# Softmax sums of a cross attention: four reciprocals of 128 columns against two block turns and one reciprocal of 16 columns

**Trace summary.** How to read it: one execution, slowest core, us unless ns; L and a number is a source line. 1 busy time by engine, 2 the same in 40 slices (tenths; PEclk the granted TensorE clock), 3 DMA queues, 4 the chain that set the end, 5 groups by cost and what they waited for, 6 DMA issues and landing times. The chain is left out here.

```text
span 3063.8 us, 53816 instructions
## 1 busy us (share of the span) xinstructions
PE 2815.1 (92%) x18280; PEld 1988.2 (65%) x18280; DVE 2197.7 (72%) x3383; ACT 1399.8 (46%) x2015; POOL 1597.7 (52%) x1053
## 2 busy tenths in 40 slices
PE   8999999969999999999999999999999969899996
PEld 6888888854654654554554554555455449899996
DVE  4555555558688688778778778778778774488886
ACT  3222222245544554554554554554554532366665
POOL 3222222217547547546546646645645616477885
PEclk9999999989999999999999999999999989999998
DMA  9000000020010010010010010010010024388886
GB/s 268 16 16 15 16 15 16 15 62 1 1 36 1 1 36 1 1 36 1 1 36 1 1 36 1 1 36 1 1 36 1 1 83 156 125 221 224 230 236 183
DMA packets 135358, 165.76 MB, mean 54 GB/s; under 512 B 14992, under 2 KB 105360, under 8 KB 135056
## 3 DMA queue, kind: packets, MB, share of 16 engines
q1 hardware_dynamic: 110752, 132.72, 13.5%
q0 software_dynamic: 14304, 18.75, 3.5%
q10 hardware_dynamic: 10000, 10.38, 1.4%
HBM read 115.92 MB, written 45.90 MB: 53 GB/s over the span
## 5 line engine op out<-in xcount | busy, mean ns | idle before, releaser
L813 POOL TENSOR_SCALAR raw<-raw 128x1024 f32<-128x1024 f32 x416 | 683.2, 1642 | 157.2 <-ACT raw L1058 131.8
L1058 ACT ACTIVATE raw<-b_ps 128x1024 f32<-128x1024 f32 x416 | 410.7, 1021 | 331.6 <-PE b_ps L836 323.6
L950 PE MATMUL b_ps<-raw 128*64 128x512 f32 x1664 | 427.7, 615 | 51.9 <-POOL raw L813 51.2
L1206 DVE TENSOR_TENSOR b_acc<-b_acc,raw 128x1024 f32<-128x1024 f32 x304 | 419.6, 1380 | 68.7 <-POOL raw L813 56.8
L800 POOL TENSOR_TENSOR b_knat<-raw,b_knat 128x512 fp32r<-128x512 f32 x128 | 165.2, 1291 | 426.2 <-ACT b_knat L1014 426.2
L1666 PE MATMUL c_ps<-c_xT_l,c_w_h 128*128 128x256 f32 x1504 | 307.6, 288 | 0.5 <-DVEq L1908 0.5
L950 PEld LDWEIGHTS b_ps<-raw 128*64 128x64 f32 x1664 | 95.4, 135 | 276.7 <-POOL raw L813 162.8
L836 PE MATMUL b_ps<-b_QH,b_KT_h 64*128 64x512 f32 x1024 | 235.5, 456 | 24.1 <-ACT raw L1058 24.1
L836 PEld LDWEIGHTS b_ps<-b_QH,b_KT_h 64*128 64x128 f32 x1024 | 96.9, 185 | 238.9 <-issue 185.9
L1179 DVE RECIPROCAL b_r<-b_ps 128x128 f32<-128x128 f32 x256 | 238.5, 942 | 16.7 <-PE b_ps L856 16.7
L1666 PEld LDWEIGHTS c_ps<-c_xT_l,c_w_h 128*128 128x128 f32 x1504 | 245.6, 194 | 1.8 <-DVEq L1908 0.7
(11 more groups left out here) (265 smaller groups left out, 7358.8 us busy)
## 6 DMA issues: line engine op xcount, KB each, us to landing
c_raw<-in_L_ffn_W_dram SPq DMA_DIRECT2D x117, 512.0 KB, 5.8
xs<-zeros ACTq DMA_DIRECT2D x1, 10140.0 KB, 54.6
c_xg<-xs SPq DMA_DIRECT2D x39, 260.0 KB, 6.7
b_rows<-in_ctx_dram SPq DMA_DIRECT2D x9, 1024.0 KB, 6.0
a_xt<-in_x_dram SPq DMA_DIRECT2D x72, 64.0 KB, 2.2
b_rows<-x SPq DMA_DIRECT2D x9, 512.0 KB, 5.3
x<-a_x1t SPq DMA_DIRECT2D x64, 64.0 KB, 1.9
b_x<-x SPq DMA_DIRECT2D x8, 512.0 KB, 5.0
```

The costliest lines, as they stand in the source:

```text
L813: pool.tensor_scalar(pr, pr, HI, LO, ALU.min, ALU.max).then_inc(clipped, 1)
L950: mm = pe.matmul(bank(key)[hh * HD:(hh + 1) * HD, :], V[:, t, (2 * p + hh) * HD:(2 * p + hh + 1) * HD], place(unit(p, j, a))[:, hh * B:(hh ...
L1058: ins = act.activation(place(unit(p, j, a)), both(key), ACT.Exp, scale=SCALE)
L1206: dve.tensor_tensor(total, total, pr, ALU.add).then_inc(acc_ready, 1)
```

**Timings so far.**

| | us |
|---|---|
| median of 3 runs (lowest to highest) | 3085.69 (3082.78 to 3089.83) |
| profiled execution, its own time | 3065.52 |
| its span in the trace | 3063.8 |
| busy TensorE / VectorE / ScalarE / GpSimd | 2815.1 / 2197.7 / 1399.8 / 1597.7 |
| mean granted clock of TensorE | 0.976 |
| the reciprocals of L1179, 256 of 942 ns | 238.5 |
| the additions into `acc` of L1206 from `raw`, 304 of 1380 ns | 419.6 |

**Task.**

```python
q = (lat @ Wq).reshape(b, n, HEADS, DHEAD).transpose(0, 2, 1, 3)       # n = 512
kv = ctx @ Wkv                                                         # ctx: 1024 rows
k, v = jnp.split(kv, 2, axis=-1)
...
k = apply_rope(k, cos[None, None], sin[None, None])
attn = jnp.einsum('bhnd,bhsd->bhns', q, k) * DHEAD ** (-0.5)
attn = jnp.clip(attn, -11.0, 11.0)
attn = jax.nn.softmax(attn, axis=-1)
out = jnp.einsum('bhns,bhsd->bhnd', attn, v)
...
return out @ Wo + bo
```

**Patch.** The bank with the sums is turned in blocks of 32x32 into `r`. In each turned block a row holds one sum 32 times, so one column of each of the 16 blocks is enough: those 128x16 values are inverted into the new tile `rc`. A second turn reads each of them 32 times and writes the 128x512 inverses to `r`. The three instructions stand at three of the four places where the reciprocals stood; the second and the third wait for the one before. The bank is free after the first turn.

```diff
+        rc = sb("b_rc", [P, B // 32])
...
-                LINKS = 2 * CT + 2
+                LINKS = 2 * CT + 2 + 2 * (2 * PG)
...
-                            ins = dve.reciprocal(r[:, a * P:(a + 1) * P], bank(key)[:, a * P:(a + 1) * P])
-                            if a == 3:
-                                drain(key, ins)
+                                drain(key, dve.transpose(r[:, :], bank(key)))
+                            elif a == 1:
+                                wait_drained(dve, key, b)
+                                link(dve.reciprocal(rc[:, :], r[:, :].rearrange("p (n c) -> p n c", c=32)[:, :, 0]), b)
+                            elif a == 2:
+                                link(dve.transpose(r[:, :].rearrange("p (n c) -> p n c", c=32),
+                                                   rc[:, :].unsqueeze(2).broadcast_to([P, B // 32, 32])), b)
 
                         def o_scaled(p):
-                            wait_drained(dve, ("sum", g, p), b)
...
-                                    if p and at in ((1, 0), (2, 0), (2, 1), (3, 0)):
-                                        inverse(p - 1, ((1, 0), (2, 0), (2, 1), (3, 0)).index(at))
+                                    if p and at in ((1, 0), (2, 0), (2, 1)):
+                                        inverse(p - 1, ((1, 0), (2, 0), (2, 1)).index(at))
...
-                        for a in range(4):
+                        for a in range(3):
                             inverse(PG - 1, a)
```

**Forecast.** TensorE was taken to set the pace, but VectorE at the end of each first half; first halves 8 x (2.3 + 2.9) = 42 us plus second halves 2 us gave 44 us less, 3,042 us, range 3,018 to 3,074.

**Outcome.** Faster: a run takes 0.55% less time than it did.

The changed kernel takes 3061.99 us in the median of 5 runs (3056.77 to 3069.87), the kernel before 3082.78 (3071.54 to 3089.83): a ratio of 0.9945, with 0.9922 to 0.9967 as its 95% interval, so 10 to 24 us less. Timed again beside the same kernel before, it took 3067.88 for 3079.27 us, 0.9954 (0.9937 to 0.9972). The medians differ by 20.8 and 11.4 us; the two ratios stand for 17 and 14 us. It is faster, by about a quarter to a half of what was forecast.

A forecast was written before the change was run, and what follows sets the result against it.

The forecast's parts named there:

- What VectorE is freed of: In each of 64 pairs, 1.9 us of turns, small reciprocal and waits replace 3.8 us of reciprocals, gaining VectorE 1.9 us.
- That this moves the last addition by 2.3 us: In the last pair of each of eight first halves, the last addition into the running sums comes about 2.3 us earlier.
- That freed time of earlier pairs is carried into the last: Two or three times 1.9 us less VectorE backlog stands ahead of the last addition of a first half.
- That the clock stays up: Behind each of eight first halves, if TensorE's gap closes, its clock need not fall: 0.42 of 7 us, 2.9 us.
- The second halves: At the end of second halves, waits are shorter and the clock stays: perhaps 8 x 0.3 = 2 us gained.
- Slower: Turns over 1.7 us each, or keeping GpSimd from memory, delay last additions: about 3,101 us; chance of slower 0.04.

**Why the prediction was wrong in its size.**

The forecast was 44 us less, 3042 us with 3018 to 3074 as the range. Two comparisons measured 20.8 us (10 to 24) and 11.4 us (9 to 19). The direction and the place were right, the time lay in the range; the gains of the last addition and of the clock were too large. The main cause: additions on VectorE and clips on GpSimd hold each other up, so that of the 1.8 us of VectorE's time freed in the last of a half's four pairs of heads only 0.7 us came out of that pair's length in first halves, and nothing in second halves. Over the eight first halves that is 6.0 us, where 18 were forecast. (The length of a pair is the time on TensorE from the sums over rows of the pair before to its own.)

**What VectorE is freed of: right.** The forecast put two turns of 0.7 us, a small reciprocal of 0.2 and two waits of 0.15 in place of 3.8 us: 1.9 us a pair. Measured were 0.704 twice, 0.246 and two waits of 0.19, so 1.8 us freed. The Trainium skill, Vector Engine (DVE) Microarchitecture Reference, section "The reshape front-end and per-opcode configuration", says that the 32x32 reorder is pipelined to one element per cycle and lane; the trace agrees in so far as a turn of 512 columns (0.704 us) costs about what the scaling of 512 columns does (0.682).

**That this moves the last addition by 2.3 us: the step that failed.** The forecast had the last addition of a first half come 2.3 us earlier and TensorE's wait for it close. It came 0.7 us earlier (the last pair took 15.1 us for 15.8), and the wait went from 2.6 to 1.9 us; the last pair of a second half stayed at 16.5 us. The forecast counted VectorE's busy time as a backlog that any shorter instruction reduces. But an addition on VectorE, with both inputs in SBUF, and a clip on GpSimd take turns: an undisturbed addition takes 1.23 us and a clip 1.04, and in the changed kernel with every inversion left out four clips in a row took 8.53 us with an addition every 2.16 us. Before, a reciprocal of 0.95 us ran while the clip did, so it cost almost nothing; taken away, it leaves VectorE waiting for the clip (in the whole cross attention its additions waited 56.8 us for clips in `raw` before, 113.1 after) or an addition that is held up (the seven additions of that last pair took 10.4 us before, 11.1 after). The Trainium skill, SBUF — State Buffer, section "Who interferes with whom", states this: a VectorE instruction with two SBUF inputs contends with a GpSimd instruction that reads SBUF, one with at most one such input, outside the modes that use two ports, does not. The traces agree: a clip that starts with an addition takes 2.08 us, and the same whether a reciprocal, a turn or nothing follows the addition; so clips advance under reciprocals and turns, and not under additions.

**The main cause, by experiment.** With GpSimd's clip cut to half of its columns in the last pairs, VectorE's work unchanged, the changed kernel fell from 3062 to 3010.5 us, and the last pairs of first and second halves from 15.1 and 16.5 us to 13.3 and 13.6. With all inversion left out instead, the kernel took 3054.9 us and the last pair of a first half did not shrink at all (15.4 us); in second halves, where VectorE has other rows to normalise as well, it did, by 0.6 us. So the last pairs of the first halves are limited by clips and additions together, not by the inversion. The counter-test agrees: with the clips cut, the kernel with four reciprocals took 3052.3 us and the one with turns 3010.5, and the change is worth 41.8 us. The forecast's mechanism holds once the clips are out of the way.

**That freed time of earlier pairs is carried into the last: wrong.** The forecast reckoned with two or three times 1.9 us. But in the pair before the last, VectorE waited for clips where the reciprocals had been: from addition to addition it stayed 2.16 us, and the eight third pairs of first halves took 136.2 us in both kernels.

**That the clock stays up: wrong.** TensorE's clock falls to half for a time behind a first half, and the forecast expected 2.9 us back in each of eight batches, 23 in all. The 2.9 us were read from one window, in which 0.58 of the clock was granted, and that was one of the two deep falls of its trace: over the eight windows of 7 us, half clock cost 15.9 and 19.5 us in two traces of the kernel before, so 23 us were not there to be had. Nor did the wait ahead of it close. The clock still fell behind six and five of the eight first halves and cost 11.2 and 8.1 us there in two traces of the changed kernel, about 8 us less. This was given back elsewhere: from one batch to the next half clock cost 1.7 and 5.1 us before, 8.5 and 10.2 after, and over the whole cross attention 30.7 and 37.5 before, 35.8 and 34.1 after (half of the time recorded at half clock). On balance the clock gave nothing.

**The sum.** Between the first and the last sums of the cross attention, the means of two traces are 1753.9 us before and 1742.5 after: 11.4 us less. Of those, 6.0 are the last pairs of the first halves, 1.7 and 0.9 the third and second pairs of the second halves, 8.1 the stretch from the last sums of the first halves to the first of the second, and 5.2 go back at the change of batch (430.8 us before, 436.1 after, over seven changes). The second halves were forecast at 2 us. Of the 8.1 us, half clock is 3.8 (28.9 us before, 25.1 after), and another 3.9 are a wait of TensorE of 2.0 us for normalised rows of the next batch, which came four and seven times in eight before, four and three times after. That the change bears on this wait is not shown: it differs as much between two traces of the kernel before. The 11.4 us lie within both measured intervals. That the first comparison gave 20.8 us is not accounted for beyond this: two traces of the same kernel before differ by 13.9 us, and in two traces of the changed kernel the experts' stage alone by 9.8. The larger figure is taken as spread, which was not shown.

**Slower:** it was held possible if a turn took more than 1.7 us or kept GpSimd from memory. A turn took 0.704 us, and clips ran on beneath it; neither was the case.

**What to carry to other kernels.**

Before pricing an instruction that is to be made shorter on a busy engine, look at what runs beside it: if its neighbours on the engine wait for a resource that another engine holds meanwhile, the instruction stands in a shadow and its time is free. Add up the time for which the two engines exclude each other (here 1.23 us of addition and 1.04 of clip a unit, 2.16 as measured) and compare that with the pace of the engine that leads. Hold a price that was read from one window against all the windows of its kind: the sum may be more than there is to win. And where one kernel's executions differ by as much as the change is worth, compare the lengths that are the same in every batch, and take a second trace before explaining the rest.

**What the runs showed of the hardware beyond that.**

TensorE's clock behind a first half does not hang on its last wait alone: in two traces of the changed kernel TensorE waited 1.89 us for the last addition in all 16 first halves, and over the 7 us behind it the granted clock was 1.00 five times and 0.79 or less eleven times. With GpSimd's clip cut in half in the last pairs the wait was 1.7 us and the clock 1.00 in all eight windows; with the four reciprocals and the same cut the wait was 2.5 us and the clock 0.76 in all eight. What decides at 1.89 us stays open.

A wait of VectorE for its own small result cost 0.19 us, three quarters of the 0.246 us that the reciprocal of 16 columns took.
